# Softplus terms summed by three accumulating DMAs, router casts on ScalarE, and row-paired products in a Mamba + mixture-of-experts layer

**Trace summary.** The page is one execution under the profiler, slowest core; times in us unless marked ns, Lnnn a source line. Parts: engine busy times, 40 slices in busy tenths (PEclk is TensorE's granted clock), DMA queues, the critical chain, the costliest instruction groups (busy, mean ns, idle before and its releaser), DMA issues.

```text
span 1161.0 us, 14206 instructions
## 1 busy us (share of the span) xinstructions
PE 1057.2 (91%) x4386; PEld 621.4 (54%) x4386; DVE 825.9 (71%) x1139; ACT 687.1 (59%) x1321; POOL 674.9 (58%) x328
## 2 busy tenths in 40 slices
PE   9988699989989989999998996877999999999995
PEld 3333244435435435334443542423698898999895
DVE  5499899999999999999999999999441111111111
ACT  2677568758857856865874783554454444444440
POOL 6666665656676677677667667767334334333333
PEclk9999999899989989999988987888999999999998
DMA  2232523523452362254254335366179888888872
GB/s 57 71 103 81 148 90 108 130 93 110 127 145 80 111 161 92 97 143 136 77 157 125 99 102 144 111 183 173 38 194 203 198 209 187 196 195 208 190 178 21
DMA packets 102044, 153.07 MB, mean 132 GB/s; under 512 B 11106, under 2 KB 82226, under 8 KB 101968
## 3 DMA queue, kind: packets, MB, share of 16 engines
q1 hardware_dynamic: 84976, 127.58, 37.5%
q0 software_dynamic: 16992, 24.58, 11.3%
HBM read 126.03 MB, written 18.21 MB: 124 GB/s over the span
## 4 chain that ended last, share of the span: by engine, by line
PE 32%; issue 31%; POOL 20%; DVE 11%; ACT 4%; DMA 1%; POOLq 0%; DVEq 0%; SPq 0%; ACTq 0%
PE hp L1320 13%; POOL hc L632 12%; PE yp L1340 8%; DVE dbu L1593 5%; DVE hst L1576 5%; PE work L1340 5%; POOL lists L607 4%; PE y_ps L1193 2%; POOL h_all L600 2%; PE tr L1298 2%; ACT decay_ps L907 1%; PE work L1152 1%; DMA du<-sp_one 1%; PE work L1106 1%; PE work L1105 1%
## 5 line engine op out<-in xcount | busy, mean ns | idle before, releaser
L632 POOL TENSOR_TENSOR hc<-hst,c_bc 128x1536 f32<-128x1536 f32 x126 | 433.0, 3436 | 231.9 <-DVE dbu L1593 228.0
L1193 PE MATMUL y_ps<-hc,ident 128*128 128x512 f32 x756 | 392.9, 661 | 76.4 <-POOL hc L632 76.3
L907 ACT ACTIVATE decay_ps<-delta,a_neg 128x512 f32<-128x512 f32 x384 | 258.0, 687 | 183.3 <-DVE hst L1576 182.4
L1193 PEld LDWEIGHTS y_ps<-hc,ident 128*128 128x128 f32 x756 | 149.3, 207 | 280.9 <-issue 172.7
L1576 DVE TENSOR_TENSOR_SCAN hst<-decay_ps,h_last,dbu 128x512 f32<-128x512 f32 x192 | 232.7, 1267 | 4.3 <-ACT decay_ps L907 2.0
L1576 DVE TENSOR_TENSOR_SCAN hst<-decay_ps,dbu 128x512 f32<-128x512 f32 x192 | 220.9, 1205 | 5.8 <-ACT decay_ps L907 3.7
L662 POOL DMA_INDIRECT out<-ys,token x72 | 111.9, 1554 | 192.6 <-DMA out<-ys,token 69.4
L1593 DVE TENSOR_TENSOR dbu<-du,b_bc 128x1536 f32<-128x1536 f32 x128 | 222.8, 1741 | 0.3 <-DVE du L1434 0.2
L1025 ACT ACTIVATE xp<-tr,affine 64x256 f32<-64x256 f32 (+3 forms) x160 | 77.5, 536 | 138.0 <-PE tr L1298 137.5
L1320 PE MATMUL hp<-xp,w_sb 64*128 64x256 f32 (+1 forms) x1440 | 151.2, 361 | 0.0
L1320 PEld LDWEIGHTS hp<-xp,w_sb 64*128 64x128 f32 x1440 | 125.5, 187 | 19.3 <-issue 7.9
(11 more groups left out here) (228 smaller groups left out, 1004.3 us busy)
## 6 DMA issues: line engine op xcount, KB each, us to landing
b_bc<-b_scratch SPq DMA_DIRECT2D x64, 512.0 KB, 4.4
c_bc<-c_scratch SPq DMA_DIRECT2D x64, 512.0 KB, 5.3
w_sb<-w SPq DMA_DIRECT2D x40, 576.0 KB, 5.5
w_sb<-w SPq DMA_DIRECT2D x40, 288.0 KB, 4.0
w_sb<-w SPq DMA_DIRECT2D x40, 192.0 KB, 4.0
xt<-lists SPq DMA_DIRECT2D x32, 197.0 KB, 4.8
du<-sp_one POOLq DMA_DIRECT2D x7, 768.0 KB, 6.2
delta<-du POOLq DMA_DIRECT2D x7, 768.0 KB, 6.0
```

Of the source, the lines that this page charges most:

```text
L632: nc.gpsimd.tensor_tensor(hc[:, n % HS, :, :], hst[:, n % 2, :, :], c_bc[:, (n // CG) % 2, n % CG:n % CG + 1, :].broadcast_to([P, MT, CH]) ...
L907: nc.scalar.activation(decay_ps[:, m, :], delta[:, s, m, :], ACT.Exp, scale=a_neg[:, m, n:n + 1]).then_inc(decay_ready, 1)
L1193: mm = nc.tensor.matmul(y_ps[:, m, :], ident[:, :], hc[:, n % HS, m, :], start=False, stop=(n == N - 1))
```

**Starting point.**

| | before |
|---|---|
| measured, median of 3 | 1165.87 us |
| profiled execution, own time | 1162.8 us |
| its span | 1161.0 us |
| mean granted TensorE clock | 0.951 |
| VectorE busy | 825.9 us (71%) |
| TensorE matmul busy | 1057.2 us (91%) |
| ScalarE busy | 687.1 us (59%) |
| GpSimd busy | 674.9 us (58%) |
| accumulating DMA delta<-du, issue to landing | 6.0 us (median of 7, 768 KB) |
| DVE tenths in 40 slices | 5499899999999999999999999999441111111111 |
| ACT tenths in 40 slices | 2677568758857856865874783554454444444440 |

**Task.**

```python
h = onehot(x) @ W                                  # (4, 1024, 192), split below into sequences
xr = layernorm(layernorm(h)) @ in_proj_w.T
xin, res = split(xr, 2)
xin = silu(causal_conv4(xin) + conv_b)
dt, Bm, Cm = split(xin @ x_proj_w.T, [48, 64])     # 48, 16 and 16 wide
delta = softplus(dt @ dt_proj_w.T + dt_proj_b)
state_t = exp(delta * A) * state_{t-1} + delta * Bm * xin      # for each of 16 states
y = sum_n(state * Cm) + xin * D_param
h = h + (y * silu(res)) @ out_proj_w.T
t = layernorm(layernorm(h))
probs = softmax(t @ router_w); the two largest, normalized, are the gates
h = h + layernorm(h) + sum_e gate_e * (silu(t @ w1[e]) @ w2[e])
```

**Change tried.**

- Softplus: the correction is no longer built in du. Three accumulating DMAs add to delta, in turn, e (step 9), sp_one = 1 - (1 + e) (step 11) and the logarithm (step 12). VectorE's addition of the logarithm is gone, and du is made after step 15 rather than after step 14.
- Router: the casts of expert numbers and token numbers and the reciprocal of the gate, 1/(1 + r), go from VectorE to ScalarE, the latter as exp(-ln(1 + r)).
- Products over 64 and 48 rows (second part of the in projection; dt projection) are issued in pairs from the two halves of the rows. ScalarE writes xn_b and dt_sb twice for it, and weights are loaded twice (12 loads instead of 10).
- Chunk 0: the convolutions of tiles 0 and 1 are done by VectorE (4 operations each) instead of TensorE, which keeps tile 2; VectorE also normalizes the rows of chunk 1, and the other diagonals are built later.
- The 8 scatters of a chunk go one to each of steps 0 to 7. Some work of ScalarE, TensorE and VectorE moves by a step.

```diff
-SCATTERS = {0: (0, 1), 12: (2,), 13: (3, 4, 5), 14: (6, 7)}
-LAST_SCATTERS = {0: (0, 1), 2: (2, 3, 4), 11: (5,), 12: (6,), 13: (7,)}
+SCATTERS = {n: n for n in range(2 * TPC)}
...
-            def add_terms(c):
+            def add_term(c, term):
 
                 s = c % 2
-                pool.wait_ge(minus_done, c)
+                ready, src = ((exp_done, du[:, s, :, :]), (minus_done, sp_one[:, :, :]), (ln_done, sp_ln[:, :, :]))[term]
+                pool.wait_ge(ready, c)
+                if c > 1 or term > 0:
+                    pool.wait_ge(terms_added, 16 * (3 * (c - 1) + term))
                 settle(pool, passed)
-                nc.gpsimd.dma_start(du[:, s, :, :], sp_one[:, :, :], accum_op=ALU.add).then_inc(corrected, 16)
-
-            def add_correction(c):
-
-                s = c % 2
-                pool.wait_ge(corrected, 16 * c)
-                settle(pool, passed)
-                nc.gpsimd.dma_start(delta[:, s, :, :], du[:, s, :, :], accum_op=ALU.add)\
-                    .then_inc(correction_added, 16)
+                nc.gpsimd.dma_start(delta[:, s, :, :], src, accum_op=ALU.add).then_inc(terms_added, 16)
...
-                        for k in (LAST_SCATTERS if c == NCH - 1 else SCATTERS).get(n, ()):
-                            scatter(c - 2, k)
+                        if n in SCATTERS:
+                            scatter(c - 2, SCATTERS[n])
                     if c + 1 < NCH:
-                        if n == 11:
-                            add_terms(c + 1)
-                        if n == 12:
-                            add_correction(c + 1)
+                        if n in (9, 11, 12):
+                            add_term(c + 1, (9, 11, 12).index(n))
...
             def router_exp(c):
+                s = c % 2
                 act.wait_ge(soft_step, 2 * c + 2)
                 nc.scalar.activation(col[:, 1, :], col[:, 0, :], ACT.Exp).then_inc(prob_exp, 1)
+                act.wait_ge(top_step, 2 * c + 2)
+                nc.scalar.activation(row[:, s, :, ROW_E:ROW_E + 2], top_i[:, :, 0:2], ACT.Copy).then_inc(experts_cast, 1)
+                nc.scalar.activation(row[:, s, :, ROW_ID:ROW_ID + 1].bitcast(I32),
+                                     token_no[:, bass.ds(c * TPC, TPC)].unsqueeze(2), ACT.Copy)
+                act.wait_ge(prob_exp, 3 * c + 1)
+                nc.scalar.activation(col[:, 2, :], col[:, 1, :], ACT.Ln, bias=1.0).then_inc(prob_exp, 1)
+                act.wait_ge(prob_exp, 3 * c + 2)
+                nc.scalar.activation(row[:, s, :, ROW_W], col[:, 2, :], ACT.Exp, scale=-1.0).then_inc(prob_exp, 1)
 
             def norm_out(c, part):
-                dst, rows = ((xn_a, P), (xn_b, DH))[part]
+                dst, rows = ((xn_a, P), (xn_b[lower, :], DH))[part]
+                if part == 1 and c > 1:
+                    k, uses = pre_use(c, "TB")
+                    act.wait_ge(filled[k], uses + 1)
+                    nc.scalar.activation(xn_b[upper, :], work[k][0:DH, :], ACT.Identity, scale=ln_w[1], bias=ln_b[1])
...
-                nc.scalar.activation(dt_sb[:, :], work[k][DT0:DT0 + R, :], ACT.Copy).then_inc(dt_ready, 1)
+                for half in (0, DH):
+                    if half == 0 or c > 0:
+                        last = nc.scalar.activation(dt_sb[half:half + R, :], work[k][DT0:DT0 + R, :], ACT.Copy)
+                last.then_inc(dt_ready, 1)
...
-                act.wait_ge(delta_ready, c + 1)
                 if c == 0:
+                    act.wait_ge(delta_ready, 1)
                     act.wait_ge(gates_taken, 2)
+                else:
+                    act.wait_ge(terms_added, 48 * c)
+                    settle(act, passed)
...
-                    if begun and n == 8:
+                    if begun and n == 7:
...
                         if n == 6:
                             gres_out(c + 1, 0)
+                            rows_out(c + 1)
                         if n == 7:
-                            rows_out(c + 1)
+                            gres_out(c + 1, 1)
                         if n == 8:
-                            gres_out(c + 1, 1)
-                        if n == 9:
                             relu_out(c + 1, 0)
                             relu_out(c + 1, 1)
-                        if n == 10:
+                        if n == 9:
                             relu_out(c + 1, 2)
                             softplus_exp(c + 1)
                             softplus_one(c + 1)
-                        if n == 11:
+                        if n == 10:
                             softplus_minus(c + 1)
-                    if begun and n == 11:
+                    if begun and n == 10:
                         post_norm_out(c - 1, 0)
                         post_norm_out(c - 1, 1)
+                    if more:
+                        if n == 11:
+                            softplus_ln(c + 1)
+                        if n == 12:
+                            gres_out(c + 1, 2)
                     if begun and n == 13:
...
-            norm_rows(1)
-            for m in range(MT):
-                conv_out(0, m)
-                k, uses = pre_use(0, f"CONV{m}")
-                act.wait_ge(freed[k], uses + 2)
-                last = nc.scalar.activation(u_sb[:, 0, m, :], u_sb[:, 0, m, :], ACT.Silu)
-            last.then_inc(silu_done, 1)
+            for m in range(MT - 1):
+                act.wait_ge(first_conv, TAPS * (m + 1))
+                nc.scalar.activation(u_sb[:, 0, m, :], u_sb[:, 0, m, :], ACT.Silu, bias=conv_b[:, m, :])\
+                    .then_inc(first_silu, 1)
+            conv_out(0, MT - 1)
+            k, uses = pre_use(0, f"CONV{MT - 1}")
+            act.wait_ge(freed[k], uses + 2)
+            nc.scalar.activation(u_sb[:, 0, MT - 1, :], u_sb[:, 0, MT - 1, :], ACT.Silu).then_inc(silu_done, 1)
...
+            def project_pair(c):
+
+                moved(c, "TA")
+                moved(c, "TB")
+                banks = [claim(pre_use(c, u)) for u in ("IN0", "IN1")]
+                for m, k in enumerate(banks):
+                    nc.tensor.matmul(work[k][:, :], w_in_a[:, m * P:(m + 1) * P], xn_a[:, :], start=True, stop=False)
+                for m, k in enumerate(banks):
+                    side = (lower, upper)[m]
+                    nc.tensor.matmul(work[k][:, :], w_in_b[side, m * P:(m + 1) * P], xn_b[side, :],
+                                     start=False, stop=True).then_inc(filled[k], 1)
...
-            def project_dt(c, m):
+            def project_dt(c, *blocks):
                 pe.wait_ge(dt_ready, c + 1)
-                k = claim(pre_use(c, f"DT{m}"))
-                nc.tensor.matmul(work[k][:, :], w_dt_sb[:, m * P:(m + 1) * P], dt_sb[:, :],
-                                 start=True, stop=True).then_inc(filled[k], 1)
+                banks = [claim(pre_use(c, f"DT{m}")) for m in blocks]
+                for half, (m, k) in enumerate(zip(blocks, banks)):
+                    rows = slice(half * DH, half * DH + R)
+                    nc.tensor.matmul(work[k][:, :], w_dt_sb[rows, m * P:(m + 1) * P], dt_sb[rows, :],
+                                     start=True, stop=True).then_inc(filled[k], 1)
...
                         if n in (2, 3):
                             project_out(c - 1, n - 2)
-                        if n == 9:
-                            post_turn(c - 1, 0)
-                            post_turn(c - 1, 1)
                     if more:
                         if n == (4 if begun else 3):
                             project_in(c + 1, "RES0", MT)
+                        if n == 4:
+                            project_x(c + 1)
                         if n == 5:
-                            project_x(c + 1)
+                            project_in(c + 1, "RES1", MT + 1)
                         if n == 6:
-                            project_in(c + 1, "RES1", MT + 1)
+                            project_dt(c + 1, 0, 1)
                         if n == 7:
-                            project_dt(c + 1, 0)
-                            project_dt(c + 1, 1)
-                        if n == 8:
                             project_dt(c + 1, 2)
-                        if n == 10:
+                    if begun and n == 8:
+                        post_turn(c - 1, 0)
+                        post_turn(c - 1, 1)
+                    if more:
+                        if n == 9:
                             project_in(c + 1, "RES2", MT + 2)
...
-                            project_in(c + 2, "IN0", 0)
-                            project_in(c + 2, "IN1", 1)
+                            project_pair(c + 2)
...
-                convolve(0, m)
+            convolve(0, MT - 1)
...
+            def first_convolution(m):
+
+                k, uses = pre_use(0, f"IN{m}")
+                dve.wait_ge(freed[k], uses + 2)
+                if m == 0:
+                    dve.wait_ge(halo_ready, 1)
+                acc = u_sb[:, 0, m, :]
+                for tap in range(TAPS):
```

(113 more changed lines are left out.)

**Predicted.** VectorE was taken to bound the scan stage: 23 us removed, less 3 for ScalarE, plus 3 at the start, less about 1 for the router chain, so 1165.9 - 22 is about 1143.5 us, range 1136 to 1153.

**Effect.** About level: a run takes 0.37% more time than it did.

The changed kernel takes 1169.06 us (median, 1160.96 to 1177.86), the kernel before beside it 1164.49 us: a ratio of 1.0037, with a 95% interval of 1.0022 to 1.0053. It is 4.6 us slower, where 22 us less were forecast. Measured once more on another occasion, the ratio was 1.0025 (1.0006 to 1.0044). The profiled execution took 1160.96 us, the lowest of its times; a second trace, of an execution of 1167.99 us, stands further down.

What follows compares the result with a forecast made beforehand.

Steps and rivals of the forecast that it cites:

- VectorE bounds the scan stage, and what leaves it leaves the path: Scan stage: VectorE 90% busy or more; removed addition, idle time and router work save 3.3 us per chunk, about 23 us.
- The third accumulating DMA lands in time: Chunk end: DMA leaves GpSimd at 510.5 us, lands about 516.5, before du is wanted near 522; the wait should vanish.
- The forecast's way to a slower kernel: Third DMA lands after step 15, decays and du wait, some 6 us in each of 7 chunks: 1186 us; slower 0.04.
- ScalarE late with the decays, 3 us: Step 6: dt and B/C copies, 1.8 us, stand ahead of decays, making them about 0.4 us late, 3 us over 7 chunks.
- The start brings 3 us: Chunk 0: convolutions on VectorE let the first scan begin some 6 us sooner; GpSimd's gathers until 61 us leave about 3.
- The longer router chain costs 1 us in the expert stage: Expert stage: the longer router chain takes back about 1 us of the 23 us gain.
- Pairs change little: Scan stage: TensorE has slack there, so pairing its products changes little; no size given.

**Why the prediction was wrong.**

**The main cause.** The change moves the eight scatters of a chunk, which GpSimd issues, to eight steps, one each, and there GpSimd and VectorE lock each other out. Moved alone in the kernel before, they cost 23.8 us (1187.41 against 1163.64 us); put back alone in the changed kernel, they give 12.0 us (1154.49 against 1166.49). Not all of it comes back, since in the changed kernel three scatters at the old steps make GpSimd late at the end of each of chunks 2 to 6, and a small product of VectorE waits for it: 11.5 us more in the last step of these chunks by the trace. VectorE's product by B (du times B, 1.75 us) and GpSimd's product by C (state times C, 3.44 us) both read SBUF operands, and whichever starts second waits for the other; a scatter that starts after a product by B waits as well. The product by B took 2.4 to 2.6 us in six steps of each of chunks 2 to 6, and the scatter 2.34 us instead of 1.0. A step gives GpSimd 5.15 us, of which its product by C takes 3.44 beneath the scans. The rest is just the product by B, and a scatter that starts in it waits it out. With the scatters left where they were and a small product added on GpSimd in seven steps of a chunk, the kernel before took 1184.24 us, 20.6 us more, with no DMA added; so it is the two engines that collide, and traffic isn't needed for it. The forecast's sum has terms for VectorE's removed work, ScalarE, the start and the router chain. It never looked at the scatters' new steps and so priced them at nothing: this is the step that failed.

It is the page "SBUF — State Buffer" of the Trainium skill, section "Who interferes with whom", that names the cause: VectorE and GpSimd share a pair of ports, an instruction of VectorE with two SBUF inputs contends with one of GpSimd that reads SBUF, and the other "fully blocks". The traces agree: a 0.83 us product of GpSimd took 2.42 us when it began 0.01 us after the product by B, and a 64-column product of VectorE, 0.23 us alone, took 2.60 us beneath the product by C. The scan beside the product by C kept its time (three in 3.45 us, with it or without); of the tiles that it reads, the decays lie in PSUM. That this is what spares it was not tried. One thing was otherwise: a scatter that starts ahead of a product by B does not hold it (1.08 us, and the product 1.74), and there the measurement decides.

**VectorE bounds the scan stage, and what leaves it leaves the path.** Right where nothing else moved. In chunk 1, which has no scatters, 3.1 us went of the 3.3 forecast (96.5 to 93.4 us). Had chunks 2 to 6 done the same, they would take 475.7 - 15.5 = 460.2 us (475.7 is their time before); they took 482.0, so 21.8 us of loss lie on top, 4.4 a chunk.

**The third accumulating DMA lands in time.** Right. In the middle chunk it is issued at 508.0 us and lands at 514.5, and du, the product of delta and u_sb that needs it, begins without idle time at 520.5:

```profile
508.03 0.89 POOL L584 DMA_DIRECT2D delta<-sp_ln  x1
...
520.50 1.76 DVE L1492 TENSOR_TENSOR du<-delta,u_sb 128x1536 f32<-128x1536 f32 x1
```

In all seven chunks it landed 3.7 to 6.9 us before du. The forecast's way to a slower kernel, this DMA landing after step 15, did not happen.

**ScalarE late with the decays, 3 us.** About right, where it can be seen. With the scatters back, the scans waited 8.2 us in all for decays, against 5.7 before; in the changed kernel itself it is 1.6. That VectorE, held up anyway, hides the rest there is argued and not shown.

**The start brings 3 us.** Right in its mechanism, and uncertain in its size. Chunk 1, which began at 145.4 us before, began at 140.3 in the first trace of the changed kernel and at 143.0 in the second: 5.1 and 2.5 us sooner. That GpSimd's gathers cap it was right: with the first product by B at 48.1 instead of 55.7 us, the third scan waited 5.73 us, until GpSimd had done its first product by C. Three of the gathers, begun 0.3 to 0.4 us after a product by B, took 2.2 to 2.4 us instead of 1.0. The timeline of the first trace of the changed kernel:

```profile
58.84 2.20 POOL L597 DMA_INDIRECT h_all<-emb,ids_sb  x1 [0.30 <-issue]
61.35 1.01 POOL L597 DMA_INDIRECT h_all<-emb,ids_sb  x1 [0.30 <-DMA c_bc<-c_scratch]
62.38 6.80 POOL L629 TENSOR_TENSOR hc<-hst,c_bc 128x1536 f32<-128x1536 f32 x2
...
65.90 3.45 DVE L1614 TENSOR_TENSOR_SCAN hst<-decay_ps,dbu 128x512 f32<-128x512 f32 x3 [5.73 <-issue]
```

Not foreseen was that the change also cuts the filler products ahead of the first real ones from 16 to 13. This leaves TensorE idle for 1.4 to 2.2 us, and in three of the four traces with 13 its clock fell (0.83 to 0.86 over the first 60 us) and the first scans came no sooner than before. With 16 put back alone the kernel took 1163.49 us, against 1166.49 and 1169.06 with 13. By the traces the fillers explain about 1 us of this at the start of chunk 1 (141.9 against 143.0 us); the rest stays open.

**The longer router chain costs 1 us in the expert stage.** Not seen: TensorE ends its work 337.6 us after the last product by B began, against 337.8 before.

**Pairs change little.** Right: without them the kernel took 1169.70 us, 1.0032 of the kernel before, against 1.0037 and 1.0025 with them.

The sum for the second traced execution of the changed kernel (span 1166.2 us), against the 1161.0 of before: first product by B 0, chunk 0 -2.4, chunk 1 -3.1, chunks 2 to 7 +6.1 (of which the lock is about 22 and the removed work -16), last output DMAs and the rest of the expert stage +4.6, which no run explains. In the first trace (span 1159.2 us) chunk 1 begins 5.1 us sooner, chunks 1 to 7 take 3.1 us more, and what follows 0.1 us more: that execution was no slower than the one before, though the same lock took its 22 us.

**What to carry to other kernels.**

Before an instruction of GpSimd is moved, look at what VectorE does in the microseconds where it will land: where both read two operands from SBUF, the one that starts second waited for the other here, a scatter's issue waited too when it started second, and a GpSimd that was hidden beneath a scan stayed late step after step. When VectorE is relieved, the stretches in which GpSimd was free change too, so that work placed in them must be looked at again. GpSimd's busy share (58% in the kernel before) says nothing about where in a step it is free.

**What the runs showed of the hardware.**

- The issue of an indirect DMA on GpSimd (a scatter or a gather by a list of offsets) is held by a two-input product of VectorE when it starts after it: a scatter took 2.34 us instead of 1.0, a gather 2.20 instead of 1.0. With the scatters put back, one that began 0.22 us ahead of a product by B took 1.08 us and did not stretch it, and the issue of the plain accumulating DMA took 0.95 us in the middle of a product by B, as elsewhere:

```profile
503.25 1.08 POOL L605 DMA_INDIRECT lists<-row,slot  x1 [0.17 <-issue]
...
503.47 1.74 DVE L1632 TENSOR_TENSOR dbu<-du,b_bc 128x1536 f32<-128x1536 f32 x1
...
504.30 0.95 POOL L585 DMA_DIRECT2D delta<-sp_ln  x1
```

- An operation of 64 columns took 2.60 us on VectorE, ending with a 3.44 us instruction of GpSimd, and 3.82 us once in the kernel before, beside three of GpSimd that took 3.71 us together. The time stands in its row as busy time, not as idle time; only its unusual length gives it away.
- With an idle gap of 1.4 us TensorE kept its clock of 1.00 in one execution; with gaps of 1.56, 2.02 and 2.24 us it fell to the lower level for some 18 us in others.
- Pairs did run together: four passes over 64 rows, two from each half of the rows, took 1.13 us in the changed kernel, where two took 1.12 us before. The changed kernel, then the one before:

```profile
507.87 1.13 PE L1133 MATMUL work<-xn_b,w_in_b 64*128 64x512 f32 x4
...
509.67 1.12 PE L1106 MATMUL work<-xn_b,w_in_b 64*128 64x512 f32 x2
```
